# A fused attention and expert-layer block: three small VectorE steps of the routing change their place in the loop over pieces

**Trace summary.** The page is one execution under the profiler, slowest core; times in us unless marked ns, Lnnn a source line. Parts: engine busy times, 40 slices in busy tenths (PEclk is TensorE's granted clock), DMA queues, the critical chain, the costliest instruction groups (busy, mean ns, idle before and its releaser), DMA issues.

```text
span 342.0 us, 8121 instructions
## 1 busy us (share of the span) xinstructions
PE 293.8 (86%) x1853; PEld 228.6 (67%) x1853; DVE 267.7 (78%) x921; ACT 248.6 (73%) x555; POOL 236.4 (69%) x370
## 2 busy tenths in 40 slices
PE   8588878998989899899678999999999989999910
PEld 7335445664655655565377999999999978888810
DVE  6898999999999989799775686996685666766540
ACT  2868989999898989989858666776677666666400
POOL 7984275668988787878558878878887735445460
PEclk9959999999999999999999999999999999999985
DMA  7333288436469887643487889778877777785000
GB/s 215 86 99 93 74 255 217 110 104 174 151 193 203 213 207 176 91 137 141 135 268 216 281 286 317 229 232 228 224 233 207 208 226 240 222 224 156 31 16 0
DMA packets 49429, 60.86 MB, mean 178 GB/s; under 512 B 5557, under 2 KB 38095, under 8 KB 49379
## 3 DMA queue, kind: packets, MB, share of 16 engines
q1 hardware_dynamic: 42806, 43.11, 48.2%
q0 software_dynamic: 6368, 16.82, 13.7%
q10 hardware_dynamic: 208, 0.41, 0.3%
HBM read 39.90 MB, written 20.87 MB: 178 GB/s over the span
## 4 chain that ended last, share of the span: by engine, by line
PE 52%; DVE 14%; issue 11%; ACT 8%; DMA 4%; POOL 3%; SPq 3%; ACTq 2%; DVEq 1%; POOLq 0%
PE bank L817 12%; PE bank L790 11%; DVE shared L1192 3%; PE bank L794 3%; PE bank L742 3%; PE bank L718 3%; PE bank L721 3%; PE bank L733 3%; PE bank L759 3%; PE bank L669 2%; ACT shared L916 2%; PE bank L692 2%; ACT shared L1019 2%; DMA x_in<-expert_rows 2%; PE bank L769 2%
## 5 line engine op out<-in xcount | busy, mean ns | idle before, releaser
L591 POOL DMA_INDIRECT out_dram<-shared,ids x71 | 73.1, 1029 | 41.2 <-DVE shared L1645 24.0
L516 POOL DMA_INDIRECT expert_rows<-rows,slots x64 | 64.6, 1009 | 17.4 <-issue 15.5
L817 PE MATMUL bank<-w_all,shared 128*128 x568 | 69.5, 276 | 1.5 <-DVE shared L1442 1.5
L817 PEld LDWEIGHTS bank<-w_all,shared 128*128 128x128 f32 x568 | 66.3, 192 | 1.9 <-issue 1.9
L1011 ACT ACTIVATE shared<-bank,par 128x256 f32<-128x256 f32 x100 | 41.0, 470 | 23.8 <-PE bank L790 23.7
L790 PE MATMUL bank<-shared,early 128*128 128x256 f32 x200 | 47.6, 381 | 1.2 <-ACT shared L1011 1.2
L479 POOL TENSOR_SCALAR zz<-rows,negm,rstd 128x128 f32<-128x128 f32 x64 | 32.0, 510 | 23.9 <-ACT rstd L993 18.6
L790 PEld LDWEIGHTS bank<-shared,early 128*128 128x128 f32 x200 | 36.1, 191 | 5.2 <-issue 1.3
L1459 DVE TENSOR_TENSOR shared<-bank,b_bc 128x256 f32<-128x256 f32 (+1 forms) x46 | 15.8, 362 | 30.3 <-PE bank L817 20.5
L471 POOL TENSOR_SCALAR xh<-x_in,negm,rstd 128x128 f32<-128x128 f32 x64 | 29.6, 472 | 7.1 <-DVE shared L1165 6.7
L1034 ACT ACTIVATE shared<-bank,par 128x256 f32<-128x256 f32 (+1 forms) x46 | 22.6, 513 | 8.2 <-issue 4.9
(11 more groups left out here) (212 smaller groups left out, 678.0 us busy)
## 6 DMA issues: line engine op xcount, KB each, us to landing
early<-in_L_ffn_W_dram SPq DMA_DIRECT2D x25, 256.0 KB
x_in<-expert_rows SPq DMA_DIRECT2D x15, 385.0 KB, 4.0
rows<-in_L_ffn_W_dram SPq DMA_DIRECT2D x21, 256.0 KB
x_in<-in_L_attn_x_dram SPq DMA_DIRECT2D x16, 256.0 KB, 3.2
rows<-gates_rows SPq DMA_DIRECT2D x32, 128.0 KB, 5.1
full<-expert_rows SPq DMA_DIRECT2D x10, 385.0 KB, 4.4
expert_rows<-pad_rows SPq DMA_DIRECT2D x9, 385.0 KB, 8.9
full<-expert_rows SPq DMA_DIRECT2D x11, 192.5 KB, 3.1
```

The lines of the kernel that those rows point to most:

```text
L516: pool.indirect_dma_start(rows_dram, bass.IndirectOffsetOnAxis(ap=slots[:, c * CN + t:c * CN + t + 1], axis=0), rows[:, c % RR, t, :], Non ...
L591: pool.indirect_dma_start(out_rows, bass.IndirectOffsetOnAxis(ap=ids[:, u % IR, t:t + 1], axis=0), u_sb[:, k, t, :], None, bounds_check=T - 1,
L817: mm = pe.matmul((ps_q, ps_k)[k][:, t * D:(t + 1) * D], hid[:, k, f, t * P:(t + 1) * P], of_expert(w2_all, e, f * D, (f + 1) * D), start=( ...
```

**Timings so far.**

| | before |
|---|---|
| median of three runs | 346.22 us |
| lowest, highest run | 344.87, 346.59 us |
| the profiled execution | 343.75 us |
| its span, first to last instruction | 342.0 us |
| PE busy | 293.8 us, 86% |
| PE weight loads busy | 228.6 us, 67% |
| DVE busy | 267.7 us, 78% |
| ACT busy | 248.6 us, 73% |
| POOL busy | 236.4 us, 69% |
| granted TensorE clock, mean | 0.968 of full speed |

**Task.**

```python
h = _layernorm(x) * (1 + ca) + sa
x = x + ga * attn(h)
h = _layernorm(x) * (1 + cb) + sb
x = x + gb * ffn(h)

# attn
K = exp(h @ Wk1.T + bk1);  K_cum = cumsum(K) + 1e-06
S = cumsum(K * h) / K_cum
Q = sigmoid(h @ Wq1.T + bq1);  O_ar = S * Q
E = concat([0, h[1:] - O_ar[:-1]])
K2 = sigmoid(0.02 * (shifted h @ Wk2.T + bk2) / sqrt(128))
S2 = cumsum(K2 * E)
O_ma = S2 * Q2                      # Q2 from Q, shifted by a token
out = (O_ar + O_ma) @ Wproj.T + bproj

# ffn, one expert per token
assign = argmax(h @ centroids.T)
y = h + relu(layernorm_e(h) @ W1[e] + b1[e]) @ W2[e] + b2[e]
```

**Patch.** VectorE's `top` of the routing moves from ahead of two statistics of z and the error's running sum to behind them, in the turns 4, 6, 8, 10 and 12. `is_top` moves behind the second pair of statistics. In the turn 14 both stand behind `o_ma`. No instruction is added or taken away, and no wait.

```diff
                 turn = c % 2 == 0 and 0 <= r < NG
-                if turn:
-                    route(r, 0)
                 if in_a(o):
                     z_stats(o, 0)
                     z_stats(o, 1)
@@
                     plan_first(12)
                 if c == 13:
                     plan_first(2)
-                if turn:
-                    route(r, 1)
+                if turn and not first:
+                    route(r, 0)
                 if in_a(o):
                     z_stats(o, 2)
                     z_stats(o, 3)
+                if turn and not first:
+                    route(r, 1)
                 if c == 13:
                     plan_first(3)
                 if in_a(c):
@@
                     dve.wait_ge(s_b2, 16)
                     normalise_tile(0)
+                if turn and first:
+
+                    route(r, 0)
+                    route(r, 1)
                 if turn:
                     route(r, 2)
```

**Estimate beforehand.** The prediction took VectorE to bound the first stage: 2.92 + 0.99 = 3.91 us earlier after turn 12, of which GpSimd lets 3.56 reach the second stage. So 346.22 - 3.56 = 342.7 us, range 340.8 to 346.4.

**Effect.** Change in run time: -1.1%.

| | before | changed |
|---|---|---|
| median (11 runs each) | 346.59 us | 342.81 us |
| lowest, highest | 344.2, 350.35 | 340.52, 345.94 |
| ratio | | 0.9887, 95% interval 0.9852 to 0.9923 |

What follows compares the result with a forecast made beforehand.

Steps and rivals of the forecast that it cites:

- The bound and the place of the stall: First stage: VectorE has least idle time, 0.88 us in two turns; `top` waits for logits ahead of the scan, costing 0.90.
- Turns 4 to 10: First stage, turns 4, 6, 8 and 10: stalls paid back as 0.72 + 0.34 + 0.90 + 0.96 = 2.92 us.
- Turn 12: Fifth stall, 1.71 us, in the first stage: TensorE's bound lets only 0.99 us of it count.
- a wait of L1172 for L940: Sign of being wrong: VectorE's idle time comes back under another name, L1172 waiting for ScalarE's L940; no size given.
- GpSimd at the change of stages: Start of second stage: GpSimd's work, not `slots` (3.91 us earlier), limits the scatter, so the stage starts 3.56 us earlier.
- Turn 14: End of first stage: 0.28 us saved, 0.1 to 0.2 lost on dependent steps, both hidden by VectorE's 1.84 us wait.
- The step that failed: Second stage: starting 3.56 us earlier, its full stretch moves as a whole and the saving arrives at the end.
- The partial takeover: Rival, first stage: ScalarE or TensorE's own sequence becomes the bound; five turns give 2.4 us, 343.8 us; chance 0.16.
- GpSimd's chain: Rival, start of second stage: GpSimd already has no slack, so the stage starts as now, 346.2 us; chance 0.13.
- the collisions: Rival, turns from 4 on: VectorE and GpSimd meet more often, 0.50 us each, up to 348.7 us; chance 0.07.

Runs made afterwards that it cites:

- earlier: The kernel before with the opposite move, `top` ahead of gated_error (L1186) in turns 4 to 12; 348.4 us, ratio 1.0098 against before.
- ahead_of_scan: The kernel before with only the first pair of statistics moved ahead of `top`, which stays ahead of the scan; 343.32 us, ratio 0.9943 against before.
- turns_4_10: The kernel before with the change in turns 4 to 10 only, turns 12 and 14 as before; 344.43 us, ratio 0.99 against before.
- again: The changed kernel itself, run once more without alteration; 342.72 us, ratio 0.9902 against before.
- turns_4_12: The kernel before with the change in turns 4 to 12 only, turn 14 as before; 342.66 us, ratio 0.99 against before.
- turn_14: The kernel before with the change in turn 14 only, turns 4 to 12 as before; 346.88 us, ratio 1.0022 against before.

**Why the prediction was right.**

The forecast of 342.7 us met 342.81, and the mechanism up to the first table rows is the one that was forecast. Two of its terms were off, and the way from the rows to the end isn't as it was told.

**The bound and the place of the stall** held. VectorE set the pace, the wait for the logits stood in its way, and the three places of `top` (earlier, ahead_of_scan, changed) order the time as the work queued behind the wait does: 1.0098, 0.9943, 0.989 to 0.990 of before.

**Turns 4 to 10**: 2.92 us in the sum, 2.85 measured to the rows by turns_4_10. That turn 6 would give 0.34 alone is right: turns 4 to 6 took 20.27 us before and 19.93 to 19.94 in again and turns_4_12. The other two pairs, 6 to 8 and 8 to 10, gave 0.91 to 0.97 in those two profiles (0.90 and 0.96 forecast).

**Turn 12** was mis-sized. The term was put at 0.99 by TensorE's bound. From `o_ma` to `o_ma` the pair 10 to 12 became 1.35 us shorter (20.13 to 18.78 in turns_4_12), since `o_ma` itself doesn't wait for TensorE. One turn later VectorE waits for ScalarE (L1165 and L1172, 0.40 and 0.42 us, above), and turns 12 to 14 are 0.59 us longer (19.26 and 19.85). Over the four turns 0.76 us is left of it (39.39 less 38.63), not 0.99. The changed kernel has 1.00 (39.39 less 38.39), but 0.27 of that is the earlier `o_ma` of turn 14, as turn_14 shows. The engine was another too. ScalarE works without a gap from 137.13 to 146.2 in turns_4_12, where in before it still waited for TensorE in turn 13. Its L916 in before and in turns_4_12:

```profile
148.40 1.02 ACT L916 ACTIVATE shared<-bank,mod 128x256 f32<-128x256 f32 x2 [0.67 <-PE bank L769]
...
144.69 1.04 ACT L916 ACTIVATE shared<-bank,mod 128x256 f32<-128x256 f32 x2
```

The prediction had named a wait of L1172 for L940 as a sign of being wrong; in turn 13 it came, 0.42 us of it, and cost part of this term only.

**GpSimd at the change of stages** held as the limit: `slots` ends 3.78 us earlier than before (3.91 in the prediction), the scatter starts 3.58 earlier and the rows come 3.59 earlier (3.56), and turns_4_10 undoes exactly this limit. That the scatter fits to 0.02 us is in part luck: GpSimd's start behind ScalarE moved by 2.78 us, not 2.92 (145.49 to 142.71), and its next instruction, L479, took 2.13 us, not 2.28.

**Turn 14**: worth nothing, as said, and its pairs of dependent routing steps cost 0.25 us each in place of 0.12.

**The step that failed** is that the second stage moves as a whole from 170.10 on. In turns_4_12 the rows come 3.59 us earlier, but the third step of the second stage only 1.62 (188.35 to 186.73). Of the 1.97 us that are lost between, 0.40 are VectorE's. It takes the second step's rows as soon as the first's are done, and these rows don't come earlier by as much: before took them at 172.08 with no wait, turns_4_12 waits for them. So TensorE's work ahead of its last wait for `Mp` is 3.69 us earlier, and `Mp` only 3.19. The rows of VectorE and TensorE in before, then in turns_4_12:

```profile
173.12 0.60 PE L669 MATMUL bank<-ident,zz 128*128 128x128 f32 x4
174.62 0.67 DVE L1198 SCALAR_TENSOR_TENSOR Mp<-bank,shared 128x512 f32<-128x512 f32 x1
```

```profile
168.87 0.49 DVE L1420 BATCH_NORM_STATS2 bbn<-x_in 128x6 f32<-128x128 f32 x2 [0.29 <-DMA x_in<-expert_rows]
169.43 0.60 PE L669 MATMUL bank<-ident,zz 128*128 128x128 f32 x4
171.43 0.68 DVE L1198 SCALAR_TENSOR_TENSOR Mp<-bank,shared 128x512 f32<-128x512 f32 x1
```

TensorE therefore waits 2.13 us in place of 1.63, and its clock falls behind that wait, which is the other 1.57 us. The profiled execution of turns_4_12 is thus only 1.71 us below before's, 342.04 against 343.75.

That the medians still differ by 3.4 us has a likely reason: executions of before have falls of the clock too, and its profiled execution took less time than most (343.75 at a mean clock of 0.968, against a median of 346.07 for the 33 runs on that chip, which spread from 343.55 to 348.48 with mean clocks from 0.951 to 0.977). The runs on that chip allow an estimate of the clock's part. At a mean clock of 0.966 to 0.972, 18 runs of before average 345.5 us and 4 of again and turns_4_12 341.5; at 0.96 and less, 10 average 347.7 and 14 343.4. At like clock the difference is thus 4.0 to 4.4 us, and the medians keep 3.4 of it, because executions of the change are more often at the lower clock (14 of 21, before 10 of 33, 0.96 and less). That puts the price of the clock in the medians at 0.6 to 1.0 us, an estimate. Where these falls lie can't be read from a mean, so how much of it is the fall at the change of stages stays open; and that the forecast, which left the clock out, came within 0.2 us of the median is to that extent luck.

**The rivals.** The partial takeover gave 2.4 us; 3.9 (2.7 to 5.1) were measured, and the stretches rule it out. GpSimd's chain does become the limit, but only for the last 0.2 us (3.78 for `slots`, 3.58 for the scatter). Of the collisions, `error` (L1179) beside GpSimd's L487 was 1.18 us long before and 1.19 in turns_4_12, and from turn 8 to 12 the longest was 0.80, where before had 0.81.

**What to carry to other kernels.**

On an engine that sets the pace, look for the instruction that waits for something the critical work behind it doesn't need, and move it behind that work, to where its input has long been there. Everything queued behind such a wait pays for it; in the later place the wait here was gone, or 0.15 us. Count the gain at each hand-over: what the next engine can win by itself (2.58 against 3.57 us here) and what the queue behind it allows (0.16 us of issue gap). Don't put dependent small instructions next to each other: two of them cost 0.25 us each here, and 0.12 with an independent one between.

**What the runs showed that I had not expected.**

A microsecond gained on one engine can lengthen another's wait: TensorE's grew from 1.63 to 2.13 us and more, because the table's rows behind the first came earlier by less than TensorE's work did. Its clock then fell to half for some microseconds, and that took 1.25 to 2.44 us each time; the rest of the 19.54 to 21.84 us against 18.25 is VectorE's later `Mp` (in the longest, a wait of 1.04 us for the second step's rows is in it). Eight matmuls of 128x256 took 3.47 us there, and 1.89 at full clock. In all four profiles with transposes without a reader in these waits the clock was 1.00 from 160 to 190 us.
